# A graph network on one core: one fp32 number for an edge's two ends, edges gathered in three parts

**Trace summary.** How to read it: one execution, slowest core, us unless ns; L and a number is a source line. 1 busy time by engine, 2 the same in 40 slices (tenths; PEclk the granted TensorE clock), 3 DMA queues, 4 the chain that set the end, 5 groups by cost and what they waited for, 6 DMA issues and landing times.

```text
span 925.3 us, 21391 instructions
## 1 busy us (share of the span) xinstructions
PE 746.0 (81%) x8760; PEld 633.6 (68%) x8760; DVE 771.1 (83%) x1153; ACT 557.0 (60%) x983; POOL 64.8 (7%) x69
## 2 busy tenths in 40 slices
PE   6482247786777878999988997599999999999992
PEld 3381247776767867899978886577777777777761
DVE  6056699999999988767689788988999999999946
ACT  0105657667677766877796875466555555555544
POOL 0054000000001000000012001200000000000003
PEclk9776558989999989999999999599999999999996
DMA  6521000000000000100000000000000000000002
GB/s 188 149 76 33 1 1 1 1 2 1 1 1 2 2 1 26 31 15 2 1 1 1 2 1 1 2 1 2 2 2 1 0 0 0 0 0 1 2 1 72
DMA packets 23860, 14.57 MB, mean 16 GB/s; under 512 B 2436, under 2 KB 23138, under 8 KB 23783
## 3 DMA queue, kind: packets, MB, share of 16 engines
q1 hardware_dynamic: 15833, 8.40, 3.1%
q10 hardware_dynamic: 5870, 2.57, 1.0%
q0 software_dynamic: 2080, 2.51, 0.9%
HBM read 11.86 MB, written 6.40 MB: 20 GB/s over the span
## 4 chain that ended last, share of the span: by engine, by line
PE 39%; DVE 39%; ACT 7%; issue 6%; ACTq 4%; POOL 4%; DMA 0%; DVEq 0%; PEldq 0%; POOLq 0%
DVE hot L1010 17%; PE ps L624 13%; DVE score_bufs L1027 10%; PE ps L540 10%; PE ps L604 7%; PE ps L613 5%; ACTq L918 3%; DVE nb L1167 2%; POOL arena L470 2%; DVE stats L1073 1%; POOL rstd L454 1%; ACT score_bufs L801 1%; ACT xs L813 1%; ACT L801 1%; PE ps L519 1%
## 5 line engine op out<-in xcount | busy, mean ns | idle before, releaser
L540 PE MATMUL ps<-nb,score_bufs 125*125 125x129 f32 x2500 | 316.8, 282 | 69.7 <-DVE score_bufs L1027 68.2
L540 PEld LDWEIGHTS ps<-nb,score_bufs 125*125 125x125 f32 x2500 | 294.5, 192 | 86.8 <-DVE score_bufs L1027 74.3
L1010 DVE TENSOR_TENSOR hot<-edge_pairs,iota 128x3200 f16<-128x3200 bf16 (+1 forms) x252 | 318.9, 1311 | 24.7 <-PE ps L519 11.9
L801 ACT ACTIVATE score_bufs<-ab,nb 125x625 f32<-125x625 f32 x250 | 198.3, 819 | 52.3 <-PE ps L540 51.4
L1027 DVE TENSOR_TENSOR score_bufs<-score_bufs,arena 125x625 f32<-125x625 f32 x250 | 193.7, 802 | 38.0 <-ACT score_bufs L801 37.2
L624 PE MATMUL ps<-arena,hcur 125*128 125x500 f32 (+1 forms) x350 | 146.4, 545 | 0.2 <-ACT arena L858 0.2
L858 ACT COPY arena<-ps 125x500 f32<-125x500 f32 (+1 forms) x175 | 86.2, 537 | 82.7 <-PE ps L613 82.1
L787 ACT CAST arena<-ps 125x450 uint8<-125x450 f32 x189 | 84.7, 526 | 64.7 <-PE ps L519 64.7
L850 ACT ACTIVATE arena<-ps 125x450 f32<-125x450 f32 x189 | 90.0, 527 | 54.0 <-PE ps L604 53.6
L604 PEld LDWEIGHTS ps<-nb,hot 128*128 128x128 f16 x3150 | 94.6, 97 | 27.4 <-issue 17.0
L604 PE MATMUL ps<-nb,hot 128*128 128x50 f16 x3150 | 97.7, 186 | 17.4 <-DVE nb L1167 11.2
(11 more groups left out here) (121 smaller groups left out, 438.1 us busy)
## 6 DMA issues: line engine op xcount, KB each, us to landing
xs<-in_x_dram ACTq DMA_DIRECT2D x1, 1562.5 KB
edge_blocks<-in_src_dram SPq DMA_DIRECT2D x1, 1561.0 KB
edge_blocks<-in_dst_dram SPq DMA_DIRECT2D x1, 1561.0 KB
edge_blocks<-in_edge_weight_dram SPq DMA_DIRECT2D x1, 1561.0 KB
out_dram<-so SPq DMA_DIRECT2D x6, 250.0 KB
hot<-in_x_dram SPq DMA_DIRECT2D x1, 1250.0 KB
nb<-in_dst_dram SPq DMA_DIRECT2D x1, 390.6 KB
nb<-in_x_dram SPq DMA_DIRECT2D x1, 312.5 KB
```

Of the source, the lines that this page charges most:

```text
L540: last = pe.matmul(ps[0:P, SUM_BANK[c] + k // 3, (k % 3) * (D + 1):(k % 3 + 1) * (D + 1)], SC[n % RING][:, k * P:(k + 1) * P], nbl[:, r, 0 ...
L801: nc.scalar.activation(SC[n % RING], ab[:, j * JC:(j + 1) * JC], ACT.Sigmoid, bias=NB[l][:, r, B:B + 1]).then_inc(B_s, 1)
L1010: return nc.vector.tensor_tensor(to.rearrange("q w (v u) -> q w v u", u=2), at.rearrange("q (w u) -> q w u", u=2).unsqueeze(2).to_broadcas ...
```

**Old kernel.**

- time, median of 3: 930.07 us
- the profiled execution's own time: 927.07 us
- its span in the trace: 925.3 us
- TensorE matmul busy: 746.0 us (81%)
- VectorE busy: 771.1 us (83%)
- ScalarE busy: 557.0 us (60%)
- GpSimd busy: 64.8 us (7%)
- DMA, read and written: 11.86 MB, 6.40 MB

**Computes.**

```python
def layer(x, row, col, Ws, bs, Wn, bn, Wa, ba, gamma, beta):      # run twice
    out_self = x @ Ws + bs
    neigh = x[row] @ Wn + bn
    logits = x[col] @ Wa[:D] + neigh @ Wa[D:] + ba
    score = sigmoid(logits)[:, None]
    agg = segment_sum(neigh * score, col, N)
    ssum = segment_sum(score, col, N)
    h = gelu(out_self + agg / (ssum + 1e-6)) + x
    return layer_norm(h) * gamma + beta
# src, dst: 100000 edges, sorted by dst; x: [3125, 128] fp32
x = layer_norm(x + two_layers(x, src, dst))
h = x @ kernel
out = segment_sum(edge_weight[:, None] * h[dst], src, N)
x = layer_norm(x + relu(out + bias))
```

**Patch.** Each partition loads its 800 edges whole. VectorE forms `dst * 3125 + src` as one exact fp32 number, ScalarE and VectorE split the weights into two fp16 halves of one word, and each is written to a DRAM table of 32-edge rows. The search for the first edge of a pair of windows compares in one instruction with one sample a partition and refines with 13 matmuls. The first 3 of 13 blocks ("near") are gathered and transposed first, the other 10 come in while the first 13 groups are counted, and weight parts are gathered last and transposed among the attention steps. The self products of layer 0 also move among the attention steps, and the logit products among the groups. x is loaded twice: in rows of 12.8 KB a partition for the transposes, and in tiles of 512 B rows for the residual. The loads of layer 0's weights stay on ScalarE's queue, the rest go to SyncE's.

```diff
+    for q in range(BANKFULS):
+        place(1 + 3 * q, ("self", q, 0), 7)
+    for k in range(4):
+        place(23 + 4 * k, ("parts", k, 0), 7)
...
+        src_e = cut(P, K).bitcast(I32)
+        dst_e = cut(P, K).bitcast(I32)
+        prev_e = cut(P, K).bitcast(I32)
+        wgt_e = cut(P, K)
+        scaled = cut(P, K)
+        rest = cut(P, K)
+        both_e = cut(P, K)
+        parts_e = cut(P, K).bitcast(F16).rearrange("p (k j) -> p k j", j=2)
+        above = cut(P, COLS * P)
+        rise = cut(P, T + 1)
+        below = cut(P, COLS * T).rearrange("p (c b) -> p c b", b=T)
...
+        KEYS_AT = 5
 
         NBU = -(-T // 3)
-        U_ALL = NBU + 2 * BANKFULS
+        PART_HALVES = ((0, 8), (8, COLS))
+        HALVES = ((NEAR, NEAR + 8), (NEAR + 8, COLS))
+        FIRST_UNITS = [("wide", u, 0) for u in range(NBU)]
+        AFTER = {k: [("logit", q, 0) for q in span_of] for k, span_of in enumerate(((0, 1), (2, 3), (4, 5), (6,)))}
+        AFTER.update({KEYS_AT + 1 + q: [("edges", q, h) for h in HALVES] for q in range(2)})
+        UNITS = FIRST_UNITS + [u for g in sorted(AFTER) for u in AFTER[g]]
...
-            sp.dma_start(samp_i, dst.rearrange("(p b e) -> p b e", b=T, e=BLOCK)).then_inc(samp_in, 16)
-            for f, a in enumerate((src, dst, edge_weight.bitcast(I32))):
-                over = bass.AP(a.tensor, 0, [[BLOCK, LASTB + 1], [1, SLOTS]])
-                sp.dma_start(blocks[:, f * SLOTS:(f + 1) * SLOTS], over).then_inc(blocks_out, 16)
+            by_k = "(p k) -> p k"
+            sp.dma_start(dst_e, dst.rearrange(by_k, k=K)).then_inc(dst_in, 16)
+            sp.dma_start(prev_e[1:P], dst[0:E - K].rearrange(by_k, k=K)).then_inc(dst_in, 16)
+            sp.dma_start(src_e, src.rearrange(by_k, k=K)).then_inc(src_in, 16)
+            sp.dma_start(x_rows, x.rearrange("(p t) d -> p t d", p=P)).then_inc(x_in_s, 16)
+            sp.dma_start(wgt_e, edge_weight.rearrange(by_k, k=K)).then_inc(wgt_in, 16)
+            sp.dma_start(wideN[:, 1, 0:D], Wn[1]).then_inc(w_in[1], 16)
+            sp.dma_start(wa2[:, 1, :], Wa[1, D:2 * D].partition_broadcast(D)).then_inc(w_in[1], 16)
+            sp.dma_start(wa1[:, 1:2], Wa[1, 0:D].unsqueeze(1)).then_inc(w_in[1], 16)
+            sp.dma_start(biasN[:, 1, 0:D], bn[1].partition_broadcast(P)).then_inc(w_in[1], 16)
+            sp.dma_start(ba_b[:, 1:2], ba[1:2].partition_broadcast(P)).then_inc(w_in[1], 16)
+            sp.dma_start(wideS[:, 1, :], Ws[1]).then_inc(w_in[1], 16)
+            sp.dma_start(biasS[:, 1, :], bs[1].partition_broadcast(P)).then_inc(w_in[1], 16)
+            sp.dma_start(xs[:], x.rearrange(tiles, p=P)).then_inc(xs_in, 16)
+            for l in range(L):
+                sp.dma_start(gam[:, l, :], gamma[l].partition_broadcast(P)).then_inc(w_in[1], 16)
+                sp.dma_start(bet[:, l, :], beta[l].partition_broadcast(P)).then_inc(w_in[1], 16)
+            sp.dma_start(kern[:], kernel1).then_inc(w_in[1], 16)
+            sp.dma_start(bi1[:], bias1.unsqueeze(1)).then_inc(w_in[1], 16)
...
-            pool.wait_ge(blocks_out, 48)
+            pool.wait_ge(z_out, 16)
             pool.wait_ge(bidx_ok, 1)
             for c in range(COLS):
-                pool.indirect_dma_start(fetched[:, c].rearrange("p f e -> p (f e)"), None, blocks,
-                                        bass.IndirectOffsetOnAxis(bidx[:, c:c + 1], 0)).then_inc(fetch_in, 16)
-            pool.wait_ge(half_ok, 1)
-            pool.wait_ge(prep_ok[2], 1)
-            nc.gpsimd.tensor_tensor(e_f[5], e_f[4], e_16[2], ALU.subtract).then_inc(rest_ok, 1)
-            pool.wait_ge(prep_ok[3], 1)
-            nc.gpsimd.tensor_tensor(e_f[5], e_f[5], e_16[3], ALU.subtract).then_inc(rest_ok, 1)
+                pool.indirect_dma_start(near_z[:, c, :] if c < NEAR else far_z[:, c - NEAR, :], None, z_words,
+                                        bass.IndirectOffsetOnAxis(bidx[:, c:c + 1], 0)).then_inc(near_in if c < NEAR else far_in, 16)
+            pool.wait_ge(w_out, 16)
+            for c in range(COLS):
+                pool.indirect_dma_start(parts_w[:, c, :], None, w_words,
+                                        bass.IndirectOffsetOnAxis(bidx[:, c:c + 1], 0)).then_inc(parts_in, 16)
+            pool.wait_ge(half_ok, 2)
...
-            pe.wait_ge(consts, 1)
-            for b in range(T):
-                pe.wait_ge(cmp_ok, b + 1)
-                for i, (w0, w1) in enumerate(COUNT_SPLIT):
-                    last = pe.matmul(ps[0:1, 4 + i, 0:w1 - w0], ones16[:], cmp_[:, b, w0:w1], start=(b == 0), stop=(b == T - 1))
-            last.then_inc(row_ps, 1)
-            def nodes(l):
-                pe.wait_ge(x_in_s, 16)
-                pe.wait_ge(consts, 2)
+            pe.wait_ge(above_ok, 1)
+            for c in range(COLS):
+                last = pe.matmul(ps[0:P, 7, c * (T + 1):(c + 1) * (T + 1)], above[:, c * P:(c + 1) * P], rise, start=True, stop=True)
+            last.then_inc(rows_ps, 1)
...
+            features_turned(0)
+            pe.wait_ge(w_in[0], LOADS[0])
+            pe.wait_ge(wide_ok, 1)
+            for i in range(len(FIRST_UNITS)):
+                unit(pe, i)
             pe.wait_ge(bidx_ok, 1)
-            pe.matmul(ps[0:1, 7, 0:1], caught[:, 0:1], ones[:], start=True, stop=False)
-            pe.matmul(ps[0:1, 7, 0:1], caught[:, 1:2], ones[:], start=False, stop=True).then_inc(sum_ps, 1)
-            pe.wait_ge(et_sb, 8)
+            for a in (1, 0):
+                pe.wait_ge(key_ok, 2 - a)
+                for c in range(NEAR):
+                    last = edge_transpose(pe, (4, 7)[a], c, a, c)
+                last.then_inc(near_ps, 1)
             pe.sem_inc(A_bank, FREE_A)
             for G in range(READY[0]):
                 count_group(pe, G)
+                for u in AFTER.get(G, []):
+                    unit(pe, UNIT_NO[u])
+            pe.wait_ge(near_sb, 2)
+            pe.wait_ge(caught_ok, 2)
+            pe.wait_ge(weights_ok, 1)
+            for k in range(3):
+                last = pe.matmul(ps[0:1, 7, 0:1], caught[:, k:k + 1], ones[:], start=(k == 0), stop=(k == 2))
+            last.then_inc(sum_ps, 1)
...
+            act.dma_start(wideN[:, 0, 0:D], Wn[0]).then_inc(w_in[0], 16)
+            act.dma_start(wa2[:, 0, :], Wa[0, D:2 * D].partition_broadcast(D)).then_inc(w_in[0], 16)
+            act.dma_start(wa1[:, 0:1], Wa[0, 0:D].unsqueeze(1)).then_inc(w_in[0], 16)
+            act.dma_start(biasN[:, 0, 0:D], bn[0].partition_broadcast(P)).then_inc(w_in[0], 16)
+            act.dma_start(ba_b[:, 0:1], ba[0:1].partition_broadcast(P)).then_inc(w_in[0], 16)
+            act.dma_start(wideS[:, 0, :], Ws[0]).then_inc(w_in[0], 16)
+            act.dma_start(biasS[:, 0, :], bs[0].partition_broadcast(P)).then_inc(w_in[0], 16)
+            by_rows = "(p b) w -> p (b w)"
+            act.wait_ge(z_ok, 1)
+            act.dma_start(z_table.rearrange(by_rows, b=T), both_e).then_inc(z_out, 16)
+            act.wait_ge(scaled_ok, 1)
+            nc.scalar.copy(parts_e[:, :, 0], scaled).then_inc(parts_ok, 1)
+            act.wait_ge(rest_ok, 1)
+            nc.scalar.copy(parts_e[:, :, 1], rest).then_inc(parts_ok, 1)
+            act.wait_ge(parts_ok, 2)
+            act.dma_start(w_table.rearrange(by_rows, b=T), parts_e.rearrange("p k j -> p (k j)").bitcast(F32)).then_inc(w_out, 16)
...
+            for a in (1, 0):
+                act.wait_ge(near_ps, 2 - a)
+                copy_edges((4, 7)[a], 0, a, 0, NEAR).then_inc(near_sb, 1)
...
+                if G == KEYS_AT:
+                    key = key16[:, 0:NEAR, :]
+                    nc.scalar.activation(key, key, ACT.Square, bias=minus_mid[:]).then_inc(square_ok, 1)
...
+            nc.vector.memset(rise[:, T:T + 1], 1.0)
             dve.wait_ge(wins_ok, 1)
-            dve.wait_ge(samp_in, 16)
-            link(nc.vector.tensor_scalar(samp[:], samp_i[:, :, 0], 1.0 / WIN, None, ALU.mult))
-            nc.vector.memset(ones16[:], 1.0).then_inc(consts, 1)
-            for b in range(T):
-                nc.vector.tensor_scalar(cmp_[:, b, :], wins, samp[:, b:b + 1], None, ALU.is_gt).then_inc(cmp_ok, 1)
+            dve.wait_ge(prev_0, 1)
+            dve.wait_ge(dst_in, 32)
+            first_of = [v.rearrange("p (b e) -> p b e", e=BLOCK)[:, :, 0] for v in (dst_e, prev_e)]
+            link(nc.vector.tensor_scalar(samp[:], dst_e[:, 0:1], 1.0 / WIN, None, ALU.mult))
+            link(nc.vector.tensor_tensor(rise[:, 0:T], first_of[0], first_of[1], ALU.subtract))
+            nc.vector.tensor_scalar(above, wins, samp[:], None, ALU.is_gt).then_inc(above_ok, 1)
+            dve.wait_ge(src_in, 16)
+            nc.vector.scalar_tensor_tensor(both_e, dst_e, float(N), src_e, ALU.mult, ALU.add).then_inc(z_ok, 1)
+            dve.wait_ge(iotas, 3)
+            link(nc.vector.tensor_copy(first_t[:], win_i[:]))
+            link(nc.vector.tensor_scalar(first_z[:], first_t[:], float(N), None, ALU.mult))
+            link(nc.vector.tensor_copy(iota_f[:], small_i))
```

(212 more changed lines are left out.)

260 lines of the change are left out of this document (88 added, 172 removed).

**After the run.** The kernel now needs 3.3% less time.

The change makes the kernel faster: the ratio of its executions to those of the kernel before is 0.967, with a 95% interval of 0.9645 to 0.9695. The profiled execution took 897.92 us and another 899.39 us, against 930.07 us before, 31 us less. Two more executions, of 938.54 us at a granted clock of 0.81 and of 2452.86 us at 1.00, are left out of the ratio; neither has a trace, and their cause stays open. The kernel holds a second, general branch, which runs when the flag comes out as 0; whether the execution of 2452.86 us took it is not known, and none of the 16 executions of the four kernels built from this one took longer than 925 us.

What follows compares the result with a forecast made beforehand. The prediction took the prologue as a chain of latencies bound by no engine: the flag 53 us earlier, less 7 us given back, makes 46 us off 930, so 884 us, range 871 to 900 us.

Steps and rivals of the forecast that it cites:

- The prologue is a chain of latencies: Prologue, up to the flag at 135.19 us: bound by no engine; the change brings the flag near 82 us, 53 us earlier.
- Indices near 16 us, edge numbers in DRAM near 18, x copied in time, groups near 41 us: Prologue loads: indices no longer wait behind 25 comparisons and ScalarE's blocked queue; groups start near 41 us instead of 103 us.
- VectorE copies x in time: Prologue, VectorE: besides copying x and the first products and splitting weights, it should get to the keys near 34 us.
- The second queue may hold the groups to about 40 us: Prologue, second load queue: tiled x ahead of layer 1's last weights may hold VectorE's arrival at the keys to about 40 us.
- The groups' stretch grows to 41 us: Counting of 13 groups: 32 us, plus far keys about 5 us, counts of caught edges 2 us, waits 2 us.
- 7 us given back in the attention: First attention stretch: seven self copies on busy VectorE cost 5 us, four transposed weight-part copies on ScalarE about 2 us.
- The sum: Whole kernel: 53 - 7 = 46 us off 930, later stages unchanged, giving 884 us.
- The rival: Prologue queues: crowding lands near edges no earlier, far keys and late pieces add 12 us; about 942 us; slower 0.03.

**Why the prediction was right in its range and wrong in two terms.**

The change took 31 us off, about 899 us, inside the forecast range of 871 to 900 us but at its edge, 15 us above the 884 us called likeliest. The main cause of the measured gain: the first counted group starts at 63.9 us instead of 103.3 us. Of these 39.4 us, 14.1 are the first gather, which starts at 36.5 us instead of 50.6. The other 25.3 lie between the first gather and the first group. Before, the last gather landed at 77.2 us, and 26.1 us of splitting and transposing all edge arrays followed. After, only the keys of the 3 near blocks are formed and transposed ahead of the first group; the keys of the other 10 blocks and the weight parts come later. This split of the gain is read off the traces, and no run puts the splitting and transposing back.

Two runs show what the first group must not wait for. With the gathers of the far edges and of the weight parts waited for ahead of the first group, the kernel took 922.8 us, 24 us of the gain gone. That is the price of waiting for the 13 gathers of weight parts, which the change itself added, and so not a share of the gain against the kernel before, which fetched everything in 13 gathers. The first group still started 17 us earlier than before the change, although the gathers ended 9 us later, as it followed the last gather by 0.2 us and not by 26.1. With the far edges alone waited for the kernel took 901.8 us, a loss of 3 us that is not clear of noise: fetching the near blocks first brings next to nothing as built. In all four kernels that were run beside the changed one, the time moved as the start of the first group did, within about 2 us.

Point by point:

- **The prologue is a chain of latencies and the gain is made there: held.** Groups start 39.35 us earlier, the flag that ends the prologue comes 30.36 us earlier, and the spans differ by 29.3 us.
- **Indices near 16 us, edge numbers in DRAM near 18, x copied in time, groups near 41 us: this failed, by 23 us.** The indices came at 21.6 us, the edge numbers at 36.5, the edge weights at 33.9, and the groups at 63.9. These times had no rate for the loads under them, and the changed transfers are slow. Before, block copies inside DRAM ran beside x at up to 297 GB/s and a DMA share of 0.99. After, the large transfers have 125 partitions, and from 16 to 36 us 109 to 132 GB/s passed at a share of 0.31 to 0.33. With each of them cut into 112 and 13 partitions, same bytes and same rows, the share was near 1.0 and the rate 199 to 270 GB/s between 8 and 24 us, the groups started at 42.8 us, and the kernel took 879.2 us. The Trainium skill (DMA: Bandwidth & Descriptors, "Why a DMA increments its semaphore by 16 and not by 1") gives a reason: a DMA runs on the largest number of engines, 16 at most, that divides the slowest dimension longer than one of both sides. For 125 that is 5, by the page's rule, and for 112 it is 16. The trace agrees: 5 of 16 is 0.31. No run counts the engines or tries another cut.
- **VectorE copies x in time: not so, but no run gives a price.** It splits the edge weights before it copies transposed x. x was transposed from 29.5 us on, the weights came at 33.9, and the copies began at 40.4. With the transfers cut in two the order was the same and the groups still started within 2 us of the forecast 41, so that late loads are the larger part.
- **The second queue may hold the groups to about 40 us: the mechanism held, the size did not.** Layer 1's last weights stood behind the second load of x, in 512 B rows, on SyncE's queue, and were used at 62.55 us, after 6.4 us of idle VectorE. With that load of x moved to the end of the queue the kernel took 892.2 us and the groups started at 56.6 us.
- **The groups' stretch grows to 41 us (32 of one-hots, 5 of far keys, 2 of counts, 2 of waits): held.** It was 40.9 us.
- **7 us given back in the attention, 5 for seven self copies of layer 0 on VectorE and 2 for weight parts: too large, by 3 to 6 us.** From the flag to the load of x for the outer norm it was 227.9 us before and 228.9 us after. VectorE's busy time in it rose by 3.9 us (214.6 to 218.5) and its idle time fell from 13.3 to 10.4 us: about three quarters of the added work is met by less waiting. To call the stretch bound by VectorE at 96.8 of 104 us busy was not enough to price the copies in full. The size is uncertain: the granted clock was 0.94 against 0.93 before, and in the traces of the four kernels built from the changed one the same attention took 230.4 to 232.0 us at 0.92 to 0.94, so that 1 to 4 us were given back.
- **The sum.** A start 23 us late and a give-back forecast 6 us too large leave 17 us between forecast and result, and between the two profiled executions the gain is 29.2 us, 17 short of the forecast 46. Against the medians 15 are missing; the profiled execution before was 3 us below its median.
- **The rival, slower at 942 us because the round trips and the doubled x crowd the queues so that near edges land no earlier: it did not happen.** The crowding was there (the write of 0.4 MB was issued at 17.0 and seen complete at 36.5 us), but the gathers still began 14 us earlier than before.

**What to carry to other kernels.**

Read the DMA share of a stretch in which nothing but loads runs. Here a flat third did not mean a full queue: the same bytes cut at 112 partitions moved at twice the rate, so the number of partitions is worth a look before order or size. A new copy in a loop whose engine is 94% busy can cost less than its duration, as part of it goes into idle time: here 3.9 us of added VectorE work came with 1 us, and at most 4 us, of added time. And when a chain is shortened, the next wait takes over: fetching the near blocks first brought nothing measurable, because a load that nobody had needed early stood in front of it.

**What the runs showed of the hardware.**

Three times the share did not give three times the rate. At a DMA share of 0.31 to 0.33 the transfers moved 109 to 132 GB/s, at a share near 1.0, with each cut into 112 and 13 partitions, only 199 to 270 GB/s, so a busy engine moved less when all were at work. Bytes and rows were the same over the whole load, though not in each stretch.

An issue can hold a queue for many microseconds behind a large transfer: the first load behind the x load in 512 B rows stood 20.96 us in the changed kernel, and 2.39 us was the longest issue at that place when this load of x came last. The short ones behind it were issued only afterwards.

The issue of one gather depends on what VectorE does. First with all gathers waited for and VectorE idle, then in the changed kernel with VectorE writing one-hots:

```profile
72.89 1.21 POOL L561 DMA_INDIRECT nb<-edge_weight_parts,bidx  x1 [0.30 <-issue]
```

```profile
69.58 2.15 POOL L561 DMA_INDIRECT nb<-edge_weight_parts,bidx  x1 [0.30 <-issue]
```

1.21 against 2.15 us. Not every work of VectorE does this: while it copied x from PSUM (40.39 to 42.39 us in the changed kernel), the gather issued at 40.84 us took 1.21 us as well. Why the one-hots slow it, no run here shows.
